# A four-layer kernel on 8 cores: statistics, low parts, filler products and small loads moved to other places in their queues

## The chip, the cores and the metric

The kernel runs on the 8 cores of one Trainium2 chip, each core on 2 of 16 batches; no core waits for another. The metric is the device time in microseconds of the slowest core. A profiled execution gives one trace, read here on its slowest core, core 1.

## What is computed

The reference applies four residual layers to `x` (16 x 256 x 512), with a context `ctx` of the same shape. Of each layer only the form matters here:

```python
x = x + tanh(g_xattn[0]) * long_conv(ctx, ctx, layernorm(x), taps, D)     # mixing
x = x + tanh(g_ffn[0])   * (shared_mlp + top2_of_8_experts)(layernorm(x))  # experts
x = x + tanh(g_xattn[1]) * cross_attention(layernorm(x), ctx, mask)        # attention
x = x + tanh(g_ffn[1])   * mlp_of_group(layernorm(x))                      # last mlp
```

In `long_conv`, for each of 32 heads of 8 rows, the products `k_i * v_j` of all row pairs are convolved causally with the head's filter of 512 taps, `D` times the product is added, and the result is multiplied with the query row and summed. In the experts each token goes through a shared MLP and the two experts with the greatest softmax value of a router.

## The kernel before, in words

Each core holds 4 row tiles of 128 x 512 (`x`). Five engines run lists of instructions of their own, in order: SyncE (`sp`, only DMAs), GpSimd (`pool`), ScalarE (`act`, also some DMAs), TensorE (`pe`) and VectorE (`dve`). They meet at semaphores (`wait_ge`, `then_inc`), and a wait holds up everything behind it in the same list. Between mixing and experts, and between experts and attention, all engines wait for one another. Matrix products of high accuracy are made from a high part (a rounded copy, by ScalarE) and a low part (the difference, by DVE or GpSimd): three products replace one.

**Mixing** (`mix_phase`, from line 136). Two row tiles are normalised (`statistics(0)`, `normalise(0)`), transposed by TensorE (`turn`), and copied to `qq` by ScalarE. SyncE loads the 32 filters into a zero-padded tile `pad`; DVE adds `D` to its first tap; the tile is written to memory as `taps_pad` (line 202) and read back per head as a skewed 128 x 512 matrix (`skew`, ten slots, line 207). Per head `h`, TensorE multiplies the skewed matrix with products of context rows (`convolve`, line 396, eight instructions), which GpSimd (`products`) and ScalarE (`squares`, line 310) make for four heads at a time. DVE multiplies with the queries (`gate`, lines 517 to 522) and adds halves (`half`, line 530); GpSimd adds quarters (line 288); after every four heads TensorE sums (`sums`, line 413 and on) and ScalarE copies (`oc`, line 359). Beside this GpSimd makes low parts (`split`), one behind the quarter of each head in `PIECES`: two of the mask, three of the projection weights (`w_lo`), four of the context rows (`cr_lo`). `w_raw` lies in `gu_raw`; so ScalarE waits for the three `w_lo` (line 367, after the copy of group 4) before it issues the four loads of the first expert pair's gates into `gu_raw` (line 369). `squares(7)`, for heads 28 to 31, comes behind it in ScalarE's list. After head 31 TensorE makes four key products (line 469), which wait for all low parts, with the last `sums` and the second `rows_back` (transposes of the result, line 425) between them. DVE adds those rows to `x`, normalises, and TensorE turns the last two tiles; ScalarE and DVE make `zhi`, `zlo`. DVE also makes the first gates' low part `gu_lo` (line 575, four instructions), after which SyncE loads pair 1's gates (line 225).

**Experts** (`moe_phase`). TensorE makes the router's products, then `gate_up(0)`; after its first gate product it waits for ScalarE's copy of the router's result (line 734) and turns it (line 833). ScalarE's list begins with a wait for pair 1's gates (`gu_in`), their four high parts (line 725) and two key high parts (line 721), and then that copy. DVE makes pair 1's low parts (`gate_low(1)`, line 922), then routes (lines 884 to 908). SyncE's list: the down weights (line 635), the load of pair 2's gates once pair 1's low parts are there (line 640), twelve copies of key parts to memory (line 112), the router's rows `cw_rows` (line 671) and their copies `cwb` to all partitions (line 658). GpSimd multiplies the hidden rows of pairs 1 to 4 with `cwb` (line 708). Pair 2's high parts (line 725) come behind ScalarE's high part of the first of these.

**Attention** (`attention_phase`, `ffn_phase`). SyncE issues loads of a bias, a mask column and two mask tiles (lines 1090 to 1093), then the fills of the score operands (`fill`, line 1084), two DMAs per unit. TensorE makes the value products of the second batch (line 131), then the score products of unit 0 (line 1373), one query product (line 121) between each two; DVE takes maxima (line 1432) and TensorE turns them (line 1334).

## Time and profile before

| what | us |
|---|---|
| median of 3 runs (lowest, highest) | 427.33 (427.22, 429.27) |
| the profiled execution's own time | 425.75 |
| its span on core 1, the slowest | 424.0 |
| spans of the 8 cores | 418.3 to 424.0 |
| busy on core 1: TensorE, DVE, GpSimd, ScalarE | 366.9, 267.1, 185.7, 176.5 |

On core 1, mixing reaches to 90.9 us, the experts to 230, attention and the last MLP to the end. Busy time says how long an engine's instructions ran; it doesn't say who was waited for. TensorE is busy for 87% of the span, so what counts is where it stands still and at which of its two clock levels it runs (1.00 is full, 0.50 half).

### The profile page before, as it was taken

What the parts mean: (1) busy time and instruction counts of PE and PEld (TensorE: products, weight loads), DVE (VectorE), ACT (ScalarE), POOL (GpSimd) and SP (SyncE); (2) the same over time, 40 slices, a digit from 0 to 9 for tenths busy, and PEclk for the clock granted to TensorE, in tenths of its full rate; (3) what the DMA queues carried; (4) which work ended last, traced back from release to release, by engine and by line L of the source; (5) the groups of instructions that cost most, each with busy time, mean ns of one, the idle gap of its engine ahead of it and who ended that gap; (6) DMA issues with size and microseconds to landing.
All of it is one profiled execution on the core that took longest, in us unless ns stands there. A gap on an engine that the chain in (4) does not pass through costs nothing. (4 is left out here: it accounts for less than half of the span.)

```text
span 424.0 us, 5439 instructions; the slowest of 8 cores (418.3 to 424.0 us)
## 1 busy us (share of the span) xinstructions
PE 366.9 (87%) x1756; PEld 253.1 (60%) x1756; DVE 267.1 (63%) x462; ACT 176.5 (42%) x318; POOL 185.7 (44%) x186
## 2 busy tenths in 40 slices
PE   0599997959999999999995699999898999359796
PEld 0499896847888888888884434433232323247585
DVE  4578687887336370735456247888689866378572
ACT  2251310654224332403214116888577777327070
POOL 3347886248003130312103218723479973336631
PEclk9999999979999999999999655599799999959899
DMA  5999993053943767302013722879963341355041
GB/s 147 172 265 232 231 259 116 9 216 88 360 107 117 174 190 230 102 2 74 0 76 99 200 62 65 202 192 279 242 183 91 108 128 54 91 229 177 22 149 49
DMA packets 28304, 61.37 MB, mean 145 GB/s; under 512 B 5094, under 2 KB 5222, under 8 KB 27504
## 3 DMA queue, kind: packets, MB, share of 16 engines
q1 hardware_dynamic: 26404, 56.20, 47.7%
q10 hardware_dynamic: 1872, 4.82, 3.8%
q8 instruction: 14, 0.23, 0.2%
q14 instruction: 14, 0.11, 0.1%
HBM read 51.75 MB, written 9.61 MB: 145 GB/s over the span
## 5 line engine op out<-in xcount | busy, mean ns | idle before, releaser
L1432 DVE TENSOR_REDUCE att_nmax<-att_psS 128x1 f32<-128x512 f32 x128 | 80.5, 683 | 22.0 <-PE att_psS L1373 22.0
L1306 ACT ACTIVATE att_pt<-att_psB 128x512 f32<-128x512 f32 x128 | 70.3, 602 | 25.1 <-PE att_psB L1384 16.7
L1373 PE MATMUL att_psS<-att_qk 56*128 56x512 f32 x128 | 59.9, 552 | 8.8 <-DVE att_nmax L1432 4.8
L1384 PE MATMUL att_psB<-att_qk 56*128 56x512 f32 x128 | 56.2, 522 | 1.9 <-ACT att_pt L1306 1.9
L708 POOL TENSOR_TENSOR moe_hid<-moe_hid,cwb 128x512 f32<-128x512 f32 x12 | 19.1, 1591 | 83.7 <-DVE moe_hid L935 59.7
L1373 PEld LDWEIGHTS att_psS<-att_qk 56*128 56x128 f32 x128 | 25.2, 221 | 49.8 <-DVE att_nmax L1432 25.2
L396 PE MATMUL mix_psY<-mix_kv,mix_skew 128*128 128x288 f32 (+3 forms) x256 | 46.2, 339 | 4.5 <-DMA mix_skew<-taps_pad 4.5
L396 PEld LDWEIGHTS mix_psY<-mix_kv,mix_skew 128*128 128x128 f32 x256 | 42.3, 199 | 9.1 <-issue 4.8
L1205 POOL TENSOR_TENSOR att_qk<-att_mrow,ident 4x512 fp32r<-4x512 f32 x32 | 33.0, 1031 | 32.6 <-ACT att_mrow L1265 31.4
L935 DVE TENSOR_TENSOR moe_hid<-moe_psU,moe_act_g 128x512 f32<-128x512 f32 x15 | 10.4, 690 | 49.7 <-issue 29.6
L765 ACT ACTIVATE moe_act_g<-moe_psG 128x512 f32<-128x512 f32 x15 | 9.0, 599 | 59.1 <-PE moe_psG L808 59.1
L1326 PE MATMUL att_psO<-att_pt,att_va 128*32 128x512 f32 x224 | 31.4, 637 | 0.9 <-ACT att_pt L1306 0.5
L1384 PEld LDWEIGHTS att_psB<-att_qk 56*128 56x128 f32 x128 | 23.9, 207 | 10.5 <-issue 5.8
L288 POOL TENSOR_TENSOR mix_zq<-mix_zs 128x176 f32<-128x176 f32 x32 | 18.4, 580 | 21.9 <-DVE mix_zs L530 21.7
L1519 POOL TENSOR_TENSOR ffn_dn_lo<-ffn_dn_raw,ffn_dn_hi 128x512 fp32r<-128x512 f32 x12 | 19.3, 1643 | 10.6 <-ACT ffn_dn_hi L1539 10.6
L517 DVE TENSOR_TENSOR mix_z<-mix_psY,mix_qq 128x256 f32<-128x256 f32 x32 | 13.6, 424 | 15.9 <-PE mix_psY L396 13.7
L807 PE MATMUL moe_psD<-moe_dn_lo,moe_h_hi 128*128 128x512 f32 x48 | 19.2, 399 | 0.0
L806 PE MATMUL moe_psD<-moe_dn_hi,moe_h_hi 128*128 128x512 f32 x48 | 18.9, 394 | 0.0
L808 PE MATMUL moe_psD<-moe_dn_hi,moe_h_lo 128*128 128x512 f32 x48 | 18.8, 392 | 0.0
L1656 DVE TENSOR_TENSOR ffn_gu_lo<-ffn_gu_raw,ffn_gu_hi 128x1024 fp32r<-128x1024 f32 x12 | 17.5, 1488 | 0.4 <-ACT ffn_gu_hi L1526 0.3
L530 DVE TENSOR_TENSOR mix_zs<-mix_psW,mix_z 128x352 f32<-128x352 f32 x32 | 16.3, 513 | 0.0
L806 PE MATMUL moe_psG<-zhi,gu_hi 128*128 128x512 f32 x36 | 14.3, 397 | 0.0
(303 smaller groups left out, 834.8 us busy)
## 6 DMA issues: line engine op xcount, KB each, us to landing
mix_skew<-taps_pad SPq DMA_DIRECT2D x32, 256.0 KB, 11.0
att_qk<-att_lay SPq DMA_DIRECT2D x32, 224.0 KB
gu_raw<-in_moe_gu SPq DMA_DIRECT2D x4, 1536.0 KB, 9.3
ffn_gu_raw<-in_ffn_gu SPq DMA_DIRECT2D x16, 256.0 KB, 6.5
ffn_gu_raw<-in_ffn_gu SPq DMA_DIRECT2D x8, 512.0 KB, 6.6
moe_dn_raw<-in_moe_dn SPq DMA_DIRECT2D x5, 768.0 KB, 4.3
cwb<-cw_rows SPq DMA_DIRECT2D x12, 256.0 KB
att_lay<-moe_k_hi SPq DMA_DIRECT2D x8, 256.0 KB, 7.7
```

Of the source, the lines that this page charges most:

```text
L396: mm = pe.matmul(psY[h % 3][:, lag * PAIRS:LB * PAIRS], skew[:, h % SKEWS, lag * P:(lag + 1) * P], kv[:, g % 2, h % QUAD, 0:LB - lag, :].r ...
L708: pool.tensor_tensor(hid[:, j % 2, :], hid[:, j % 2, :], cwb[:, u % 2, c, :], ALU.mult).then_inc(hid2_ok, 1)
L806: pe.matmul(o, w_hi, x_hi, start=first, stop=False)
L807: pe.matmul(o, w_hi, x_lo, start=False, stop=False)
L808: return pe.matmul(o, w_lo, x_hi, start=False, stop=last)
L1205: pool.tensor_tensor(maxrow(u, j).rearrange("p (k c) -> p k c", k=LB), mrow[rows, u % 2, :].unsqueeze(1).broadcast_to((MAXROWS, LB, P)), i ...
L1306: act.activation(pt[:, e % PTS, k, 1 - j, :], psB[(8 * e + i) % 3][:], ACT.Exp).then_inc(exp_ok, 1)
L1326: mm = pe.matmul(psOut(g)[2 * HD * h:2 * HD * (h + 1), :], va[:, b, k, h0 + h, :], pt[:, (2 * g + h // 2) % PTS, k, h % 2, :], start=(k == ...
L1373: pe.matmul(psS[n % 3][:], operand(u, j, 0)[:, cols], operand(u, j, 1), start=True, stop=True).then_inc(s_ok, 1)
L1384: pe.matmul(psB[n % 3][:], operand(e, 1 - j, 1)[:, cols], operand(e, 1 - j, 0), start=True, stop=True).then_inc(b_ok, 1)
L1432: dve.tensor_reduce(nmax[:, u % 2, j * P // 2 + k:j * P // 2 + k + 1], psS[n % 3][:], AX.X, ALU.max, negate=True).then_inc(max_ok, 1)
L1519: pool.tensor_tensor(part("dn_lo", e)[:, k, :], raw("dn", e)[:, k, :], part("dn_hi", e)[:, k, :], ALU.subtract).then_inc(dnlo_ok, 1)
```

## The change

What it does, by place:

- Mixing, start: the filters come also as an input laid out with zeros on both sides (`taps_wide`), and the skewed matrices of heads 0 to 3 (`EARLY`) are read from it at once. `D`, which it lacks, is added by DVE to the skewed matrix with a flipped identity (`early`). The two tiles of second rows get their statistics after gate 2 and are normalised after gate 3, and are turned after heads 4 and 5, not 1 and 2.
- Mixing, low parts: `PIECES` puts the three `w_lo` behind heads 24 to 26 and the four `cr_lo` behind heads 27 to 30.
- Mixing, end: `rows_back(1)` stands three products earlier; DVE waits for the last quarter, makes only two of the four `gu_lo`, and `low(0)` stands ahead of `add_rows(1)`; TensorE gets 8 and 6 spare products.
- Experts: the other two `gu_lo` open DVE's list, then routing, then pair 1's low parts; the load of pair 1's gates moves from mixing's SyncE list to this one, behind the down weights and behind a wait for all four `gu_lo`; TensorE gets 16 spare products at its end (`WARM`).
- Attention: bias and mask column are loaded from ScalarE's queue, the two mask tiles behind the second four fills; DVE's product with the mask column stands at unit 1.

```diff
--- before.py
+++ after.py
@@ -140,8 +140,9 @@
 
     PADW = L + P
     SKEWS = 10
+    EARLY = 4
     HALF = MH // KC
-    PIECES = (6, 9, 12, 14, 16, 18, 20, 22, 24)
+    PIECES = (5, 9, 24, 25, 26, 27, 28, 29, 30)
     RING = 4
     BEHIND = 3
     x, ident, mhalf, th, xn_tiles = m["x"], m["ident"], m["mhalf"], m["th"], None
@@ -155,7 +156,7 @@
     with ExitStack() as ctx:
         sb = lambda n, sh, dt=F32: ctx.enter_context(nc.sbuf_tensor(f"mix_{n}", sh, dt))
         ps = lambda n: ctx.enter_context(nc.psum_tensor(f"mix_{n}", [P, 512], F32))
-        pad = sb("pad", [MH, PADW]); skip = sb("skip", [MH, 1])
+        pad = sb("pad", [MH, PADW]); skip = sb("skip", [MH, 1]); flip = sb("flip", [P, P]); skips = sb("skips", [P, EARLY])
         cT = sb("cT", [P, MH, LB, SLOTW])
         kv = sb("kv", [P, 2, QUAD, LB, PAIRS])
         skew = sb("skew", [P, SKEWS, L])
@@ -177,7 +178,7 @@
         psK = psY[2:] + psY
 
         ident_zero = sem("ident_zero"); gains_in = sem("gains_in")
-        pad_zero = sem("pad_zero"); taps_in = sem("taps_in"); skip_in = sem("skip_in"); pad_ok = sem("pad_ok"); pad_out = sem("pad_out")
+        pad_zero = sem("pad_zero"); taps_in = sem("taps_in"); skip_in = sem("skip_in"); pad_ok = sem("pad_ok"); pad_out = sem("pad_out"); flip_zero = sem("flip_zero"); flip_ok = sem("flip_ok"); skips_in = sem("skips_in"); early_ok = sem("early_ok")
         x_in = [sem(f"x_in{t}") for t in range(ROWT)]; c_in = [sem(f"c_in{i}") for i in range(4)]
         skew_in = [sem(f"skew_in{i}") for i in range(SKEWS)]
         z_zero = sem("z_zero"); w_zero = sem("w_zero"); bn_ok = sem("mix_bn_ok"); mv_ok = sem("mix_mv_ok"); vare_ok = sem("mix_vare_ok"); rstd_ok = sem("mix_rstd_ok")
@@ -197,6 +198,13 @@
         def _(sp):
             sp.dma_start(pad[:, P - 1:P - 1 + L], d["taps"]).then_inc(taps_in, 16)
             sp.dma_start(skip[:], d["skip"]).then_inc(skip_in, 16)
+            sp.dma_start(skips[:], bass.AP(tensor=d["skip"].tensor, offset=0, ap=[[0, P], [1, EARLY]])).then_inc(skips_in, 16)
+
+            def skewed(h, source):
+                sp.dma_start(skew[:, h % SKEWS, :], bass.AP(tensor=source.tensor, offset=h * PADW, ap=[[1, P], [1, L]])).then_inc(skew_in[h % SKEWS], 16)
+
+            for h in range(EARLY):
+                skewed(h, d["taps_wide"])
             sp.wait_ge(pad_zero, 2)
             sp.wait_ge(pad_ok, 1)
             sp.dma_start(taps_pad, pad[:]).then_inc(pad_out, 16)
@@ -204,8 +212,8 @@
             for h in range(MH):
                 if h >= SKEWS:
                     sp.wait_ge(conv_ok, h - SKEWS + 1)
-                sp.dma_start(skew[:, h % SKEWS, :], bass.AP(tensor=taps_pad.tensor, offset=h * PADW, ap=[[1, P], [1, L]])
-                             ).then_inc(skew_in[h % SKEWS], 16)
+                if h >= EARLY:
+                    skewed(h, taps_pad)
 
                 if h in (2, 5, 7):
                     context(sp, {2: 1, 5: 2, 7: 3}[h])
@@ -221,8 +229,6 @@
             for b in range(BC):
                 sp.dma_start(m["mbc"][:, b, :], d["mask"][b:b + 1, :].broadcast_to((P, L))).then_inc(s["mb_in"], 16)
             sp.dma_start(m["bqk"][:], d["b_qk"]).then_inc(s["bqk_in"], 16)
-            sp.wait_ge(s["gulo_ok"], LB)
-            sp.dma_start(m["gu_raw"][:], d["moe_gu"][1]).then_inc(s["gu_in"], 16)
 
         @block.gpsimd
         def _(pool):
@@ -234,6 +240,10 @@
             pool.wait_ge(ident_zero, 1)
             pool.affine_select(out=ident[:], in_=ident[:], compare_op=ALU.not_equal, fill=1.0, base=0,
                                pattern=[[-1, P]], channel_multiplier=1).then_inc(s["ident_ok"], 1)
+            pool.memset(flip[:], 0.0).then_inc(flip_zero, 1)
+            pool.wait_ge(flip_zero, 1)
+            pool.affine_select(out=flip[:], in_=flip[:], compare_op=ALU.not_equal, fill=1.0, base=1 - P,
+                               pattern=[[1, P]], channel_multiplier=1).then_inc(flip_ok, 1)
 
             def products(g, part=slice(0, QUAD)):
 
@@ -277,7 +287,6 @@
             roots(0)
             for first in range(0, QUAD, 2):
                 products(0, slice(first, first + 2))
-            roots(1)
             products(1)
             pool.memset(r_hi[:].bitcast(F32), 0.0).then_inc(r0_ok, 1)
             pool.memset(r_lo[:].bitcast(F32), 0.0).then_inc(r0_ok, 1)
@@ -290,6 +299,8 @@
                     products(h // QUAD + 2)
                 if h in PIECES:
                     split(PIECES.index(h))
+                if h == 1:
+                    roots(1)
                 if h == HALF + 8:
                     roots(2)
             roots(3)
@@ -389,7 +400,10 @@
                 g = h // QUAD
                 pe.wait_ge(kv_ok, 2 * (h // 2 + 1) if g == 0 else 2 * (g + 2))
                 pe.wait_ge(sq_ok, g + 1)
-                pe.wait_ge(skew_in[h % SKEWS], 16 * (h // SKEWS + 1))
+                if h < EARLY:
+                    pe.wait_ge(early_ok, h + 1)
+                else:
+                    pe.wait_ge(skew_in[h % SKEWS], 16 * (h // SKEWS + 1))
                 if h >= 3:
                     pe.wait_ge(z_ok, 3 * (h - 2))
                 for lag in range(LB):
@@ -440,8 +454,8 @@
                 turn(n, psQ[n], qt_ok, qq_ok, 0)
             for h in range(MH):
                 convolve(h)
-                if h in (1, 2):
-                    turn(h + 1, psQ[h - 1], qt_ok, qq_ok, 2 * h)
+                if h in (4, 5):
+                    turn(h - 2, psQ[h - 4], qt_ok, qq_ok, 2 * BC)
                 if h >= QUAD - 1 + BEHIND and (h - BEHIND) % QUAD == QUAD - 1:
                     sums((h - BEHIND) // QUAD)
                 if h == HALF + 4:
@@ -457,8 +471,6 @@
                 b, j = divmod(i, KC)
                 if i == 2:
                     sums(MH // QUAD - 1)
-                if i == 3:
-                    rows_back(1)
                 if i < BC * KC - 1:
                     pe.wait_ge(z_ok, 3 * (MH - 2 + i))
                 else:
@@ -467,9 +479,19 @@
                 for k in range(KC):
                     for first, wt, y in ((True, w_hi, cr_hi), (False, w_hi, cr_lo), (False, w_lo, cr_hi)):
                         mm = pe.matmul(psK[i][:], wt[:, 1, k, cols], y[:, b, k, :], start=(k == 0 and first), stop=(k == KC - 1 and wt is w_lo))
+                    if i == 2 and k == 0:
+                        rows_back(1)
                 mm.then_inc(kp_ok, 1)
+
+            def spare(n):
+                for _ in range(n):
+                    pe.matmul(psO[:], cr_hi[:, 0, 0, 0:P], cr_hi[:, 0, 0, :], start=True, stop=True)
+
+            pe.wait_ge(x1_ok, BC * KC)
+            spare(8)
             for n in range(2, ROWT):
                 turn(ROWT + n, psZ[n], zt_ok, s["kraw_ok"], n)
+            spare(6)
 
         @block.vector
         def _(dve):
@@ -546,18 +568,33 @@
             dve.wait_ge(taps_in, 16)
             dve.wait_ge(skip_in, 16)
             dve.tensor_tensor(pad[:, P - 1:P], pad[:, P - 1:P], skip[:], ALU.add).then_inc(pad_ok, 1)
+            def early(h):
+
+                if h == 0:
+                    dve.wait_ge(flip_ok, 1)
+                    dve.wait_ge(skips_in, 16)
+                dve.wait_ge(skew_in[h], 16)
+                dve.scalar_tensor_tensor(out=skew[:, h, 0:P], in0=flip[:], scalar=skips[:, h:h + 1], in1=skew[:, h, 0:P],
+                                         op0=ALU.mult, op1=ALU.add).then_inc(early_ok, 1)
+
             statistics(0)
             normalise(0)
-            statistics(1)
-            normalise(1)
+            early(0)
             dve.memset(mq[:, 3, :].bitcast(F32), 0.0).then_inc(mones_ok, 1)
             dve.memset(mkr[:, 3, :].bitcast(F32), 1.0).then_inc(mones_ok, 1)
+            early(1)
             dve.wait_ge(z_zero, 1)
             dve.wait_ge(w_zero, 2)
             for h in range(MH):
                 gate(h)
                 if h >= 1:
                     half(h - 1)
+                if h < 2:
+                    early(h + 2)
+                if h == 2:
+                    statistics(1)
+                if h == 3:
+                    normalise(1)
                 if h == HALF:
                     dve.wait_ge(rhi_ok, 1)
                     dve.wait_ge(r0_ok, 2)
@@ -570,12 +607,13 @@
                 if h == HALF + 10:
                     normalise(2)
             half(MH - 1)
-            for k in range(LB):
+            dve.wait_ge(quarter_ok, MH)
+            for k in range(LB // 2):
                 dve.wait_ge(s["guhi_ok"], k + 1)
                 dve.tensor_tensor(m["gu_lo"][:, k, :], m["gu_raw"][:, k, :], m["gu_hi"][:, k, :], ALU.subtract).then_inc(s["gulo_ok"], 1)
+            low(0)
             add_rows(1)
             statistics(3)
-            low(0)
             normalise(3)
             low(1)
             low(2)
@@ -622,6 +660,7 @@
         first_ok = sem("moe_first_ok"); km_ok = sem("km_ok"); khi_ok = sem("khi_ok"); klo_ok = sem("klo_ok")
         block = ctx.enter_context(nc.Block())
         CHUNKS = MU * FC
+        WARM = 16
         TILES = BC * KC
 
         last_gates = lambda a: a.rearrange("p k f -> p (k f)")[:, 0:TILES * L].rearrange("p (t l) -> p t l", t=TILES)
@@ -633,6 +672,8 @@
         @block.sync
         def _(sp):
             sp.dma_start(dn_raw[:], d["moe_dn"][0]).then_inc(dn_in, 16)
+            sp.wait_ge(gulo_ok, LB)
+            sp.dma_start(gu_raw[:], d["moe_gu"][1]).then_inc(gu_in, 16)
             sp.wait_ge(s["mrow_out"], 16 * 2)
 
             def gates(u):
@@ -874,6 +915,9 @@
             for j in range(KC):
                 project(j)
             values(1)
+            pe.wait_ge(hid_ok, CHUNKS)
+            for i in range(WARM):
+                pe.matmul(psU[i % 2][:], m["cr_hi"][:, 0, 0, 0:P], m["cr_hi"][:, 0, i % KC, :], start=True, stop=True)
 
         @block.vector
         def _(dve):
@@ -924,8 +968,9 @@
             for j in range(CHUNKS + 1):
                 u, c = divmod(j, FC)
                 if j == 0:
+                    gate_low(0, range(LB // 2, LB))
+                    route()
                     gate_low(1, range(LB))
-                    route()
                 if j < CHUNKS:
                     dve.wait_ge(silu_ok, j + 1)
                     dve.wait_ge(up_ok, j + 1)
@@ -1087,10 +1132,6 @@
 
         @block.sync
         def _(sp):
-            sp.dma_start(bv[:], d["b_v"].broadcast_to((P, C))).then_inc(bv_in, 16)
-            sp.dma_start(mcol[:], d["mask_t"]).then_inc(mc_in, 16)
-            for b in range(BC):
-                sp.dma_start(mden[:, b, :], bass.AP(tensor=d["mask"].tensor, offset=b * L, ap=[[0, GH], [FOLD, L // FOLD], [1, FOLD]])).then_inc(md_in, 16)
             sp.wait_ge(s["mlay_out"], 16 * 2 * 2 * BC)
             for u in range(SLOTS // 2):
                 fill(sp, u)
@@ -1104,6 +1145,8 @@
             spill_second(0)
             for u in range(SLOTS // 2, SLOTS):
                 fill(sp, u)
+            for b in range(BC):
+                sp.dma_start(mden[:, b, :], bass.AP(tensor=d["mask"].tensor, offset=b * L, ap=[[0, GH], [FOLD, L // FOLD], [1, FOLD]])).then_inc(md_in, 16)
 
             def load(n):
 
@@ -1249,6 +1292,8 @@
 
         @block.scalar
         def _(act):
+            act.dma_start(bv[:], d["b_v"].broadcast_to((P, C))).then_inc(bv_in, 16)
+            act.dma_start(mcol[:], d["mask_t"]).then_inc(mc_in, 16)
             act.activation(m["first"][:], m["lowest"][:], ACT.Exp).then_inc(first_ok, 1)
             act.activation(bqs[:], m["bqk"][:, 0:KC], ACT.Copy, scale=1.0 / HD ** 0.5).then_inc(bqs_ok, 1)
 
@@ -1407,8 +1452,6 @@
         def _(dve):
             dve.memset(nmax[:], 0.0).then_inc(nmax_zero, 1)
             dve.wait_ge(nmax_zero, 1)
-            dve.wait_ge(mc_in, 16)
-            dve.tensor_scalar(mcg[:], mcol[:], th[:, 2:3], None, ALU.mult).then_inc(mcg_ok, 1)
 
             def invert(g):
                 dve.wait_ge(den_in, 16 * (g + 1))
@@ -1421,6 +1464,9 @@
                 dve.tensor_tensor(rden[:], rden[:], mden[:, g * GH // AH, :], ALU.mult).then_inc(rden_ok, 1)
 
             for u in range(UNITS):
+                if u == 1:
+                    dve.wait_ge(mc_in, 16)
+                    dve.tensor_scalar(mcg[:], mcol[:], th[:, 2:3], None, ALU.mult).then_inc(mcg_ok, 1)
                 for i in range(8):
                     k, j = divmod(i, 2)
                     n = 8 * u + i
@@ -1763,6 +1809,7 @@
     common = {
         "taps": a["L0_xattn_ssm_kernel"],
         "skip": a["L0_xattn_D"].reshape(MH, 1),
+        "taps_wide": np.pad(a["L0_xattn_ssm_kernel"], ((0, 0), (P - 1, 1))),
         "router": a["L0_ffn_router"].reshape(4, P, NE).transpose(1, 0, 2),
         "moe_gu": np.concatenate([gate, up], 2).reshape(MU, 4, P, 2 * MF).transpose(0, 2, 1, 3),
         "moe_dn": down.reshape(MU, FC, P, L).transpose(0, 2, 1, 3),
```

## Rows read from the trace of the kernel before

**Rows 1.** The timeline of mixing's start: start us, us, engine, line, operation [idle before]

```profile
9.70 1.94 PE L435 MATMUL mix_psQ<-ident,mix_xn 128*128 128x128 f32 x8 [9.70 <-DVE mix_xn L502]
...
9.95 1.27 DVE L483 BATCH_NORM_STATS2 mix_stats<-x 128x6 f32<-128x512 f32 x2
...
16.11 5.42 PE L396 MATMUL mix_psY<-mix_kv,mix_skew 128*128 128x288 f32 x16 [4.46 <-DMA mix_skew<-taps_pad]
...
21.56 0.42 DVE L517 TENSOR_TENSOR mix_z<-mix_psY,mix_qq 128x256 f32<-128x256 f32 x1 [1.59 <-PE mix_psY L396]
```

**Rows 2.** The timeline of TensorE in the middle and late heads

```profile
49.65 0.70 PE L413 MATMUL mix_psQ<-mix_zq,ident 128*128 128x256 f32 x2 [0.86 <-POOL mix_zq L288]
...
66.82 2.75 PE L396 MATMUL mix_psY<-mix_kv,mix_skew 128*128 128x288 f32 x16
```

**Rows 3.** The timeline of GpSimd and ScalarE in the late heads

```profile
58.73 2.56 ACTq L369 DMA_DIRECT2D gu_raw<-in_moe_gu  x3
...
61.34 0.42 ACT L310 ACTIVATE mix_kv<-mix_cT 128x256 f32<-128x256 f32 x1 [1.67 <-issue]
...
67.73 1.27 POOL L270 TENSOR_TENSOR cr_lo<-cwb,cr_hi 128x512 fp32r<-128x512 f32 x1
...
72.16 0.56 POOL L288 TENSOR_TENSOR mix_zq<-mix_zs 128x176 f32<-128x176 f32 x1 [1.98 <-DVE mix_zs L530]
```

**Rows 4.** The timeline at the end of mixing

```profile
76.79 0.48 PE L469 MATMUL mix_psY<-cr_hi,w_hi 128*128 128x512 f32 x1
...
78.62 4.08 DVE L575 TENSOR_TENSOR gu_lo<-gu_raw,gu_hi 128x768 fp32r<-128x768 f32 x4
...
80.20 0.70 PE L413 MATMUL mix_psW<-mix_zq,ident 128*128 128x256 f32 x2 [0.41 <-POOL mix_zq L288]
```

**Rows 5.** The timeline at the start of the experts

```profile
91.03 1.56 ACT L725 ACTIVATE moe_gu_hi<-gu_raw 128x768 fp32r<-128x768 f32 x2
...
91.10 0.77 PE L806 MATMUL moe_psD<-zhi,r_hi 128*128 128x512 f32 x1 [1.98 <-PEq L155]
...
91.89 7.50 DVE L922 TENSOR_TENSOR moe_gu_lo<-gu_raw,moe_gu_hi 128x768 fp32r<-128x768 f32 x4 [1.28 <-ACT moe_gu_hi L725]
...
92.71 0.63 ACT L721 ACTIVATE moe_k_hi<-cwb 128x512 fp32r<-128x512 f32 x1
...
96.59 0.59 ACT L734 ACTIVATE moe_lgT<-moe_psD 8x512 f32<-8x512 f32 x1 [1.26 <-PE moe_psD L808]
```

**Rows 6.** The timeline of SyncE, DVE, GpSimd and TensorE in the first expert pairs

```profile
99.47 0.33 SPq L640 DMA_DIRECT2D gu_raw<-in_moe_gu  x1
...
106.45 0.19 DVE L908 TENSOR_TENSOR moe_cw<-moe_pick,moe_rden 128x32 f32<-128x32 f32 x1
...
111.47 1.51 SPq L671 DMA_DIRECT2D cw_rows<-moe_lgT  x1
...
128.39 2.55 POOL L708 TENSOR_TENSOR moe_hid<-moe_hid,cwb 128x512 f32<-128x512 f32 x2 [23.92 <-DMA cwb<-cw_rows]
...
134.34 2.91 DVE L922 TENSOR_TENSOR gu_lo<-gu_raw,gu_hi 128x768 fp32r<-128x768 f32 x2
...
138.59 0.40 PE L806 MATMUL moe_psG<-zhi,gu_hi 128*128 128x512 f32 x1
```

**Rows 7.** Windows: length, busy us by engine, TensorE clock, DMA share, GB/s

```profile
86.00:88.00 2.00, 0.00 (x0) 0.00 (x0) 1.74 (x7) 0.25 (x1) 0.70 (x1) 1.00 0.97 399
...
96.00:97.00 1.00, 1.00 (x5) 0.81 (x4) 1.00 (x1) 0.41 (x1) 1.00 (x2) 0.67 0.00 0
```

**Rows 8.** The timeline at the start of attention

```profile
232.29 0.34 SPq L1090 DMA_DIRECT2D att_bv<-in_b_v  x1
...
234.54 1.85 SPq L1084 DMA_DIRECT2D att_qk<-att_lay  x4
...
240.52 0.80 PE L1373 MATMUL att_psS<-att_qk 56*128 56x512 f32 x2 [3.59 <-DMA att_qk<-att_lay]
...
253.41 0.41 PE L1334 MATMUL att_psM<-ident,att_nmax 128*68 128x128 f32 x1
```

## The prediction

> **What bounds the kernel now.** I read the cores first: the time is the slowest core's, core 1, in the table above. Then the slices of the span and the timeline of TensorE, to see where it stops, because a stretch in which it never stops passes every delay on. There are four places. Mixing starts late: two transposed row tiles are done at 11.6 us, then TensorE idles 4.46 us for the first skewed filter, and the first head is multiplied at 16.11 [rows 1]. From there to 76 us it runs nearly without a gap; one that this change touches is 0.86 us [rows 2]. The join of mixing and experts has short gaps and runs at half clock until 96.4 us. From the turned router result (99.3) to 227 us, in the experts, TensorE never waits; the page's slices show 9 tenths or more all through. Attention starts with a chain SyncE, fill, first product: 232.29 to 240.52 [rows 8].
>
> **The sum goes against the profiled execution**, 425.75 us (span 424.0 and 1.75 around it); the median of the runs shown is 427.33, 1.6 above. I write "frame" for times of this trace with only the delay under discussion added.
>
> **Part 1, the head of mixing.** Four filters come straight from an input laid out with its zeros; the write of the padded rows and the read after it no longer stand before head 0. TensorE can begin it right after the transposes, at 11.6; the copies add 1 MB to queues that already carry 1.4 MB, so I take 12.2 (bounds 11.6 and 13.5). That brings it 3.9 us forward. DVE's four small products are hidden in its idle time before the first gate. But the second rows' statistics now stand behind gate 2 and their normalising behind gate 3, in DVE's order. Counting from the start of head 0: gate 1 begins at +5.45 [rows 1], gate 2 with a half before it ends at 7.85, half 1 at 8.3, two statistics (1.27, and 0.5 for the rest) at 10.0, gate 3 and half 2 at 11.3, the first normalised tile at 11.85. TensorE asks for that tile after head 4, at 9.1 (two heads at 2.6, three at 1.3). It waits 2.85 us, and what follows comes 3.1 later than now. Net: -0.8. Bounds: -3.9, if the wait is hidden; +1.7, if that pause also costs half clock.
> Of the later filters, number 4 still needs the padded rows. Their write lands after 5.7 us by the page's list of DMAs; with the early copies before it, later. It is wanted at 20.0; I cost it at nothing because the wait for the tile stands right behind. The Trainium skill, "DMA: Bandwidth & Descriptors", section "Queues, rings and completion order", says that each DMA engine takes a queue's descriptors in ring order; no row here shows it.
>
> **Part 2, the middle.** The gap of 0.86 us came from GpSimd holding a quarter sum while it waited for a high part; that piece is moved away: -0.9.
>
> **Part 3, the late heads.** This is the first large cost. GpSimd's low parts of the weights move from heads 12 to 16 to heads 24 to 26. ScalarE waits for all three before it issues the four first gate loads (line 367), and its squares of the last four heads stand behind that wait, in order. Today the squares are done at 61.8, and head 28 starts at 68.1, the second of two heads in the row at 66.82 [rows 2]. Afterwards: the quarter of head 26 is added at 72.16 to 72.7, a low part takes 1.27 [rows 3], so the wait ends at 73.95; four issues take 1.6 to 2.95 [rows 3], the square 0.45: head 28 starts at about 76.2. Then heads and low parts (1.75 per head on GpSimd, against 1.3 on TensorE) run to the last low part of the context rows, at 87.1, and the key products wait for it; they start at 76.79 now [rows 4]. The last sums, 80.20 now, start at 89.9 in the frame: +9.7.
> Clock: an idle 2.0 us before 91.1 was followed by half clock until 96.4 [rows 5, 7]. It lasted 5.3 us, so it costs up to 2.6 each time. Here TensorE stands still for 8 us before head 28 and 3 before the keys. Head 28 and the transposes take 2.1 more, the key products 2.3 more: +4.4. The second rows go back three products after the sums rather than six, and meet ScalarE's copy: -0.7. The spare products (8 and 6) fill pauses; at 0.23 each they end with the vector work that they stand beside, and cost nothing. DVE's new wait for the last quarter is hidden under the key products. Mixing in all: -0.8 - 0.9 + 9.7 + 4.4 - 0.7 = +11.7 (bounds +4.2 and +15).
>
> **Part 4, the start of the experts.** The second large cost. Call the block's start T (90.9 now; all engines begin just after it [rows 5]). The load of expert pair 1's gates was issued in mixing and was there at T. Now SyncE issues it only once all four low parts of pair 0 are made, and two of them move here. Step by step:
> - DVE's two low parts beside GpSimd's mask products cost 1.87 each (7.50 for four [rows 5]): T+3.4.
> - The load, 1.5 MB, starts behind the down weights. At the 399 GB/s of [rows 7], reached while such a load runs, it takes 3.9; with the down weights ahead of it and latency I take 6.4: T+10. The page's median for such loads, 9.3, is the upper bound.
> - ScalarE waits for it at the head of its list. Then come four high parts and two key high parts, 2 x 1.56 + 2 x 0.63 = 4.4, and only then the copy of the router's result, 0.6, begun at 96.59 now [rows 5]: done at T+15.0 instead of T+6.3.
> - TensorE needs that copy after its first gate: it turns the result at T+15.1, now at 99.3, T+8.4. Routing ends at 106.64 [rows 6], 7 us after the turn: T+22.1.
> - Only then does DVE make the four low parts of pair 1, 4.1 where GpSimd is idle [rows 4]: T+26.2.
> - SyncE's load for pair 2 waits for them; it is issued at T+8.6 now. Behind it in the same queue stand twelve copies of the key parts, the router's rows and their repeated copies, 12.0 from the load to the rows' write and 16.9 more until GpSimd has them [rows 6]: T+55.3 instead of T+37.5.
> - GpSimd's factor, ScalarE's high and DVE's low parts of pair 2 follow: 8.9 later (128.39 to 137.25): T+64.2.
> - TensorE asks for pair 2 at T+47.7 now, 138.59 [rows 6]; a slack of 1.4 us is all there is today. So +16.4.
> By then it has been idle for some 7 us, and half clock costs 2.3 more. Experts: +18.7. Low end: the same queue is quicker on other cores by 3 us, +13.4 without the clock; high end with the 9.3 us load: +22. Behind pair 2 the chain repeats with the shift in it.
> The sixteen products at the end of the experts fill the wait for the next block.
>
> **Part 5, attention.** Three small loads, 2.2 us of issues, leave SyncE ahead of the fills (232.29 to 234.54 [rows 8]); ScalarE's 0.8 us of issuing lies before products that it awaits anyway. The fill may still wait for the last spill, so 1.8 of it (0 to 3). The value products run at full clock, but end earlier still before the fill: no gain. Does the full clock last? TensorE idled 3.59 us before the first score products, and between 240.52 and 253.41 each of 18 products took 0.72 [rows 8], twice the 0.36 of later full-clock stretches. Now it would idle about 3. So half clock again. The Trainium skill, "TensorE: Matmul & The Clock Gate", section "HAM oscillation — how this bites in real kernels", says that a wait for a DMA throttles the array and the next stretch starts cold; the trace agrees.
>
> **Sum:** 425.75 + 11.7 + 18.7 - 1.8 = 454.4; the runs' median lies 1.6 over this execution, so I say 455.
>
> **Rivals.**
> - *A shorter queue in the experts.* SyncE's rows path is fast enough, and only ScalarE's late copy counts: 6.7 and 2.6 for the clock, +9.3. Against it: slack is 1.4 and the path is 17.8 later. For it: issue times there depend on traffic. 425.75 + 11.7 + 9.3 - 1.8 = 445.
> - *The write of the padded rows falls behind* the early copies by over 5 us: head 4 waits, 3 to 4 us: 458.
> - *Not slower: the clock stays full.* Place: the pauses above and the first units of attention. From the first score product to the first turned maxima 18 products of 0.72 took 12.9 us [rows 8]; at full clock 6.5, and with unit 1 (DVE then limits at 0.69 a maximum) 8.6 in all. Price: 8.6, 4.4 and 2.3 in the clocks, 2.9 in the head: 18.2. It leaves +10.4, so it decides only where the two queue stalls, 9.7 and 16.4, measure under 16 together. Then the time is 426 or less. Against it: the pauses of 1.98 and 3.59 us [rows 5, 8] were both followed by half clock. Alone, with the stalls as read, it gives 436 to 446.
> - *The change doesn't do what it says*: the waits aren't there, because another instruction made them earlier. I find none in ScalarE's or SyncE's order. Part of the next line.
>
> **Chances.** Forecast (448 to 462) 0.62; short queue 0.12; padded rows late 0.08; full clock with the stalls 0.06; not slower, by clock or absent waits, 0.08; longer than all 0.04. A difference under 0.5% (2.1 us) can't be told from none here. Faster 0.05, same 0.03, slower 0.92. The range goes down to 440 (low ends of parts 3 and 4) and up to 463 (high ends of both).
>
> **What would show it.** Right: an idle of some 8 us before head 28, released by ScalarE's square, and another before the key products; ScalarE idle for about 9 us at the experts' start until the load lands; the first turned result at T+15; TensorE idle for about 7 us before pair 2, with GpSimd waiting for the repeated rows until T+55; head 0 at 12.2 and a 3 us wait for a normalised tile; the first fill 1.8 us nearer to attention's start, at half clock. Wrong: TensorE continuous through heads 24 to 31, or pair 2 entered without a wait; either takes its term out of the sum.

## The result, and the profile after

| | before | changed |
|---|---|---|
| median (lowest, highest), us | 427.27 (426.42, 429.27), 4 runs | 461.89 (460.77, 484.39), 4 runs |
| the profiled execution, its span on core 1 | 425.75, 424.0 | 462.28, 460.6 |
| ratio, 95% interval | | 1.0781 (1.0751 to 1.0811) |

The change makes the kernel slower by 8%: 34.6 us in the medians, 36.6 between the two traces. Where one die ran at a lower clock than the other (the 484.39 us, and cores 4 to 7 in the trace of `u_gates`), that is left out of the ratios and of what follows, though not of the two medians in the table.

To see where the time goes I cut every core's trace at five instructions of TensorE that all kernels have: the first sums (heads 0 to 3), the sixth sums (heads 20 to 23), the first router product (T), attention's first value product, and the end. The first two columns are times from the start of the span, the others are the lengths of the stretches between the cuts, in us. These are the medians over the cores of each kernel's profiled execution (its cores differ: the first sums come at 25.8 to 29.4 us before); the names in the last lines are those of the experiments. The ratio is that of the timed runs.

| kernel | first head | first sums | to sixth sums | to T | T to attention | attention to end | ratio (95%) |
|---|---|---|---|---|---|---|---|
| before | 16.1 | 28.0 | 36.6 | 25.7 | 141.3 | 188.8 | 1 |
| changed | 12.8 | 31.3 | 35.5 | 38.1 | 158.8 | 190.7 | 1.0781 |
| `u_pieces` | 12.9 | 29.1 | 36.6 | 24.4 | 157.6 | 190.6 | 1.0436 (1.0385, 1.0487) |
| `u_gates` | 12.7 | 28.1 | 36.0 | 37.9 | 141.2 | 191.6 | 1.0355 (1.0298, 1.0412) |
| `u_copy` | 12.6 | 29.5 | 35.5 | 38.4 | 158.5 | 190.5 | 1.0758 (1.0703, 1.0814) |
| `u_chain` | 13.1 | 27.5 | 36.5 | 39.0 | 149.6 | 189.3 | 1.0534 (1.0482, 1.0586) |
| `u_rows` | 13.1 | 29.7 | 35.5 | 38.1 | 151.5 | 189.7 | 1.0556 (1.0485, 1.0627) |
| `h_head` | 12.7 | 28.7 | 36.6 | 25.9 | 140.9 | 189.7 | 1.0011 (0.9979, 1.0043) |
| `h_pad` | 14.4 | 28.7 | 36.6 | 25.7 | 141.1 | 190.4 | 1.0008 (0.9982, 1.0034) |
| `h_padstat` | 17.9 | 30.1 | 36.6 | 25.7 | 141.1 | 190.9 | 1.0046 (1.0016, 1.0076) |
| `a_attn` | 16.5 | 28.6 | 36.8 | 25.7 | 142.0 | 190.5 | 1.0024 (0.9999, 1.0050) |
| `a_nowarm` | 15.8 | 28.4 | 36.8 | 25.7 | 141.0 | 188.7 | 0.9976 (0.9951, 1.0001) |
| `b_tail` | 15.0 | 26.9 | 37.4 | 25.3 | 140.0 | 189.1 | 0.9943 (0.9917, 0.9969) |
| `c_best` | 15.0 | 27.6 | 36.0 | 26.2 | 140.0 | 190.2 | 0.9944 (0.9915, 0.9973) |

Two stretches hold the loss: the late heads (25.7 to 38.1) and the experts (141.3 to 158.8). The rows of core 1 after, stretch by stretch. First the start of mixing, in the timeline (start us, us, engine, line, operation, idle before and what ended it):

```profile
2.18 4.73 SPq L204 DMA_DIRECT2D mix_skew<-in_taps_wide  x4
...
7.03 0.54 SPq L210 DMA_DIRECT2D taps_pad<-mix_pad  x1
...
12.84 6.02 PE L410 MATMUL mix_psY<-mix_kv,mix_skew 128*128 128x288 f32 x24 [0.95 <-POOL mix_kv L262]
...
22.95 1.23 DVE L524 TENSOR_SCALAR mix_xn<-x,mix_mv,mix_rstd 128x512 f32<-128x512 f32 x2
...
24.70 2.83 PE L410 MATMUL mix_psY<-mix_kv,mix_skew 128*128 128x288 f32 x8 [3.84 <-DMA mix_skew<-taps_pad]
...
27.32 1.06 PE L449 MATMUL mix_psQ<-ident,mix_xn 128*128 128x128 f32 x4
```

Head 0 starts 3.3 us earlier than in [rows 1] (3.9 were forecast); it waits for GpSimd's products of the context rows, 0.95 us. But the padded rows are written only at 7.03, behind the early copies, and head 4 waits 3.84 us for its filter. The normalised tile, for which I expected that pause, is done at 24.18 and hidden behind it. Head 4 lasts 2.83 us, twice a head's 1.4: the clock is at its lower level. By the sixth sums core 1 is 2.7 us late.

The late heads, the timeline of GpSimd, ScalarE and TensorE:

```profile
76.35 1.26 POOL L283 TENSOR_TENSOR w_lo<-gu_raw,w_hi 128x512 fp32r<-128x512 f32 x1
...
77.64 1.78 ACTq L380 DMA_DIRECT2D gu_raw<-in_moe_gu  x4
...
79.47 0.42 ACT L321 ACTIVATE mix_kv<-mix_cT 128x256 f32<-128x256 f32 x1 [17.06 <-issue]
...
79.98 2.83 PE L410 MATMUL mix_psY<-mix_kv,mix_skew 128*128 128x288 f32 x8 [8.99 <-issue]
...
91.89 1.27 POOL L280 TENSOR_TENSOR cr_lo<-cwb,cr_hi 128x512 fp32r<-128x512 f32 x1
...
93.21 0.50 PE L481 MATMUL mix_psY<-cr_hi,w_hi 128*128 128x512 f32 x1 [3.20 <-POOL cr_lo L280]
...
101.17 1.98 PE L488 MATMUL mix_psO<-cr_hi 128*128 128x512 f32 x8
```

Read it as a chain: the third low part of the weights ends at 77.61, ScalarE issues its four loads at 77.64, its squares follow at 79.47 after 17.06 us without work, and head 28 starts at 79.98 after 8.99 us. The key products wait another 3.20 us for the last low part of the context rows. Two windows show the clock (length, busy us of TensorE, its weight loads, DVE, ScalarE, GpSimd, then the clock):

```profile
80.00:84.00 4.00, 4.00 (x15) 3.67 (x16) 1.15 (x4) 0.15 (x1) 0.00 (x0) 0.50 0.99 258
...
92.00:96.00 4.00, 2.79 (x12) 2.33 (x13) 2.29 (x3) 1.06 (x2) 1.67 (x2) 1.00 0.00 0
```

Half clock after the first pause, full clock after the second. All eight cores make the second pause, 3.20 us long; on five of them the clock stays full, on cores 3, 4 and 7 it is at 0.50 for 3.4 us. The block then starts at 106.04.

The experts, the timeline of ScalarE, TensorE, DVE, SyncE and GpSimd:

```profile
106.08 1.87 DVE L966 TENSOR_TENSOR gu_lo<-gu_raw,gu_hi 128x768 fp32r<-128x768 f32 x2 [0.33 <-PEq L156]
...
107.97 0.33 SPq L676 DMA_DIRECT2D gu_raw<-in_moe_gu  x1
...
117.15 1.57 ACT L766 ACTIVATE moe_gu_hi<-gu_raw 128x768 fp32r<-128x768 f32 x2 [10.89 <-DMA gu_raw<-in_moe_gu]
...
121.13 0.57 ACT L775 ACTIVATE moe_lgT<-moe_psD 8x512 f32<-8x512 f32 x1
...
121.76 0.59 PE L874 MATMUL moe_psD<-ident,moe_lgT 8*128 8x8 f32 x4 [9.81 <-ACT moe_lgT L775]
...
129.07 3.56 DVE L966 TENSOR_TENSOR moe_gu_lo<-gu_raw,moe_gu_hi 128x768 fp32r<-128x768 f32 x4
...
132.70 0.33 SPq L681 DMA_DIRECT2D gu_raw<-in_moe_gu  x1
...
143.05 0.70 SPq L712 DMA_DIRECT2D cw_rows<-moe_lgT  x1
...
161.83 2.52 POOL L749 TENSOR_TENSOR moe_hid<-moe_hid,cwb 128x512 f32<-128x512 f32 x2 [34.86 <-DMA cwb<-cw_rows]
...
170.74 0.76 PE L847 MATMUL moe_psG<-zhi,gu_hi 128*128 128x512 f32 x1 [7.71 <-issue]
```

With the block's start at 106.04 the chain reads: load issued at +1.9 and there at +11.1, turn at +15.7 (8.4 before, 99.32 in the row below, with that block's start at 90.9), next load at +26.7 (8.6 before [rows 6]), rows written at +37.0, repeated rows with GpSimd at +55.8, pair 2 at +64.7 after 7.71 us of standing still. The turn in the timeline of TensorE before:

```profile
99.32 0.41 PE L833 MATMUL moe_psD<-ident,moe_lgT 8*128 8x8 f32 x4
```

Attention's start, the timeline of TensorE and SyncE:

```profile
261.41 3.82 PE L920 MATMUL moe_psU<-cr_hi 128*128 128x512 f32 x16
...
267.08 2.89 SPq L1129 DMA_DIRECT2D att_qk<-att_lay  x4
...
275.63 0.79 PE L1418 MATMUL att_psS<-att_qk 56*128 56x512 f32 x2 [5.47 <-DMA att_qk<-att_lay]
```

The fills are issued at once, 2.2 us nearer to the block's start than in [rows 8], and the first score product still comes 8.6 us after the first value product (8.2 before).

### The profile page after: what moved, and what is told of

Same layout as the page of the kernel before. It is cut to its first block and busy times, and to the rows that moved or that the text cites. A ratio compares the mean times of both kernels' runs of the same rounds, so it can differ in the third digit from the quotient of the medians.

```text
span 460.6 us, 5509 instructions; the slowest of 8 cores (446.5 to 460.6 us)
## 1 busy us (share of the span) xinstructions
PE 376.6 (82%) x1786; PEld 260.8 (57%) x1786; DVE 262.0 (57%) x466; ACT 175.8 (38%) x318; POOL 184.2 (40%) x188
## 5 line engine op out<-in xcount | busy, mean ns | idle before, releaser
L1478 DVE TENSOR_REDUCE att_nmax<-att_psS 128x1 f32<-128x512 f32 x128 | 80.4, 683 | 26.7 <-PE att_psS L1418 26.6
L1418 PE MATMUL att_psS<-att_qk 56*128 56x512 f32 x128 | 58.9, 543 | 12.1 <-DVE att_nmax L1478 6.2
L410 PE MATMUL mix_psY<-mix_kv,mix_skew 128*128 128x288 f32 (+3 forms) x256 | 50.1, 354 | 14.3 <-issue 9.0
L410 PEld LDWEIGHTS mix_psY<-mix_kv,mix_skew 128*128 128x128 f32 x256 | 45.2, 210 | 20.0 <-issue 13.7
L1418 PEld LDWEIGHTS att_psS<-att_qk 56*128 56x128 f32 x128 | 24.8, 218 | 52.6 <-DVE att_nmax L1478 25.9
L980 DVE TENSOR_TENSOR moe_hid<-moe_psU,moe_act_g 128x512 f32<-128x512 f32 x15 | 10.3, 690 | 48.1 <-issue 29.4
L1702 DVE TENSOR_TENSOR ffn_gu_lo<-ffn_gu_raw,ffn_gu_hi 128x1024 fp32r<-128x1024 f32 x12 | 18.5, 1568 | 0.4 <-ACT ffn_gu_hi L1572 0.3
L957 DVE TENSOR_TENSOR moe_h_lo<-moe_hid,moe_h_hi 128x512 fp32r<-128x512 f32 x15 | 10.6, 708 | 13.9 <-ACT moe_h_hi L784 13.8
```

The lines of the kernel that those rows point to most:

```text
L410: mm = pe.matmul(psY[h % 3][:, lag * PAIRS:LB * PAIRS], skew[:, h % SKEWS, lag * P:(lag + 1) * P], kv[:, g % 2, h % QUAD, 0:LB - lag, :].r ...
L1418: pe.matmul(psS[n % 3][:], operand(u, j, 0)[:, cols], operand(u, j, 1), start=True, stop=True).then_inc(s_ok, 1)
L1478: dve.tensor_reduce(nmax[:, u % 2, j * P // 2 + k:j * P // 2 + k + 1], psS[n % 3][:], AX.X, ALU.max, negate=True).then_inc(max_ok, 1)
```

## Experiments

The `u_` kernels undo or move one thing in the changed kernel; `h_`, `a_`, `b_` and `c_` put one part into the kernel before.

**`u_pieces`**: GpSimd's pieces back at their places.

```diff
-    PIECES = (5, 9, 24, 25, 26, 27, 28, 29, 30)
+    PIECES = (6, 9, 12, 14, 16, 18, 20, 22, 24)
```

> The changed kernel with GpSimd's pieces back at heads 6, 9, 12 to 24 and nothing else undone. Theory (ScalarE waits for the three low parts of the weights, and its gate loads and squares stand behind): the wait of 9.0 us before head 28 and the 3.2 us before the key products go, and the half clock from 78 to 84.5 with them; in the changed trace the last sums came 13.2 us later than the head of mixing explains, so the time falls by 11 to 13, from 461.9 to about 450, and head 28 follows head 27 without a gap. Rival A (DVE's heads, not ScalarE, set the pace there): the gap before head 28 stays at over 3 us and the time falls by less than 5. Rival B (given back later: the experts' load of pair 1 and its queue take up what mixing gains): mixing ends 13 earlier and the total falls by less than 8.

445.0 us, ratio 1.0436: 14.7 under the changed kernel by the ratios ((1.0781 - 1.0436) x 427), 16.9 by the medians, and both waits are gone. From the sixth sums to T it is 24.4 us on every core instead of 38.1, so 13.7 is the late heads' share. It costs 1.1 in the middle, where the old gap is back. Neither rival holds. The theory's cause is shown; its size, 11 to 13 us expected, was put too low by 2 or more.

**`u_gates`**: the experts' gate work back: all four `gu_lo` and the load of pair 1 in mixing, pair 1's low parts ahead of routing.

```diff
# SyncE, end of mixing
+            sp.wait_ge(s["gulo_ok"], LB)
+            sp.dma_start(m["gu_raw"][:], d["moe_gu"][1]).then_inc(s["gu_in"], 16)
# SyncE, start of the experts
-            sp.wait_ge(gulo_ok, LB)
-            sp.dma_start(gu_raw[:], d["moe_gu"][1]).then_inc(gu_in, 16)
# DVE, end of mixing
-            for k in range(LB // 2):
+            for k in range(LB):
# DVE, experts
-                    gate_low(0, range(LB // 2, LB))
-                    route()
                     gate_low(1, range(LB))
+                    route()
```

> The changed kernel with the experts' gate work as before: four low parts of pair 0 and the load of pair 1's gates in mixing, pair 1's low parts ahead of routing. Theory (late load, ScalarE's copy behind it, SyncE's queue behind that): the turned router result comes about 8 us after the block's start rather than 15.7, GpSimd has the repeated rows at about 38 rather than 55.8, and TensorE enters pair 2 with under 1 us of wait; the time falls by 17 to 20, to about 443. Rival A (the block is slow for another reason: its cold start or the spare products): pair 2 is still waited for by over 4 us and the time falls by less than 12. Rival B (the four low parts in mixing make its end longer by as much as 4 us): the fall is 13 to 16.

Ratio 1.0355, 18.2 under the changed kernel. T to attention is 141.2 us on cores 0 to 2 and 141.5 on core 3, against 158.8: the 17.6 comes from here, and the end of mixing doesn't get longer (37.9 against 38.1). The edit moves the load, two low parts and the order of routing together; the next three experiments separate the links. The timeline of core 0, which reaches T at 99.31:

```profile
104.96 0.41 PE L874 MATMUL moe_psD<-ident,moe_lgT 8*128 8x8 f32 x4
...
133.31 2.56 POOL L749 TENSOR_TENSOR moe_hid<-moe_hid,cwb 128x512 f32<-128x512 f32 x2 [20.57 <-DMA cwb<-cw_rows]
```

The turn needs no wait (the router ran at full clock here, so it comes at T+5.7), and the rows are there at T+34.0. Together, `u_pieces` and `u_gates` take 14.7 and 18.2 of the 33.4 us that the ratio of 1.0781 amounts to.

**`u_copy`**: one of ScalarE's instructions moved.

```diff
             act.activation(m["first"][:], m["lowest"][:], ACT.Exp).then_inc(first_ok, 1)
+            act.wait_ge(lgt_ok, 1)
+            act.activation(lgT[:], psD[1][0:NE, :], ACT.Copy).then_inc(lgs_ok, 1)
             act.wait_ge(gu_in, 16)
             gate_high(1, (0, 1))
             k_high(0)
             gate_high(1, (2, 3))
             k_high(1)
-            act.wait_ge(lgt_ok, 1)
-            act.activation(lgT[:], psD[1][0:NE, :], ACT.Copy).then_inc(lgs_ok, 1)
```

> The changed kernel with one thing moved: ScalarE copies the router's result ahead of its wait for pair 1's gates, not behind four of the high parts. Theory (two stages in a row, each late for its own reason): the turn comes at about 5 us after the block's start instead of 15.7 and routing ends near 13, but pair 1's low parts still wait for a load that lands at 11 and are done near 17, so SyncE issues the load of pair 2 at 17 to 18 instead of 26.7, and its queue of twelve key copies and the rows still stands behind it: pair 2 starts at 55 to 56 instead of 64.7. The time falls by 8 to 10, to about 453. Rival A, the shorter queue of the prediction (only the late copy counts and SyncE's path is fast enough): TensorE runs on without a wait at pair 2 and the time falls by 16 or more. Rival B (only the load counts): it falls by under 3.

458.79 us, ratio 1.0758: 1.0 under the changed kernel, within the interval. By its number that is rival B, but the trace says something else. The timeline of ScalarE on core 0, with T at 103.43:

```profile
106.45 0.59 ACT L770 ACTIVATE moe_lgT<-moe_psD 8x512 f32<-8x512 f32 x1 [3.00 <-PE moe_psD L849]
114.41 1.58 ACT L766 ACTIVATE moe_gu_hi<-gu_raw 128x768 fp32r<-128x768 f32 x2 [7.37 <-DMA gu_raw<-in_moe_gu]
...
122.11 0.21 ACT L798 ACTIVATE moe_ex<-moe_lg 128x32 f32<-128x32 f32 x1
```

The copy comes early, but routing needs ScalarE a second time, for the exponent, and that still stands behind the load. I had overlooked it; the experiment moved half of what it should.

**`u_chain`**: the same, and the exponent ahead of the load too.

```diff
             act.activation(lgT[:], psD[1][0:NE, :], ACT.Copy).then_inc(lgs_ok, 1)
+            act.wait_ge(sm_ok, 2)
+            act.activation(ex[:], lg[:], ACT.Exp).then_inc(exp_ok, 1)
             act.wait_ge(gu_in, 16)
...
-                if j == 0:
-                    act.wait_ge(sm_ok, 2)
-                    act.activation(ex[:], lg[:], ACT.Exp).then_inc(exp_ok, 1)
```

> The changed kernel with ScalarE's copy of the router's result and its exponent, the second step of routing that it makes, both ahead of the wait for pair 1's gates. In the run with the copy alone moved, the exponent still stood behind the load, at 18.9 us after the block's start, and routing ended no earlier. Theory (each link adds: ScalarE's order, the load, SyncE's queue): routing ends at 11 to 13 after the start, not 23; pair 1's low parts, for a load that lands at 11, are done at 16 to 17, SyncE issues the load of pair 2 at about 17, and the key copies and rows end 9 to 10 earlier than in the changed kernel: GpSimd has the repeated rows at 45 to 48, pair 2 starts at 54 to 57 instead of 64.7, with a wait of 5 to 8; the time is 8 to 10 under the changed kernel's, ratio to before about 1.057. Rival A (ScalarE's order alone counts): no wait at pair 2 and 16 or more under. Rival B (the load alone counts): under 3.

450.51 us, ratio 1.0534: 10.6 under the changed kernel by the ratio, 9.2 from T to attention (149.6 against 158.8). The timeline of SyncE, TensorE and GpSimd on core 5, where the block starts at 106.97:

```profile
124.35 0.33 SPq L681 DMA_DIRECT2D gu_raw<-in_moe_gu  x1
...
129.24 0.79 PE L846 MATMUL moe_psG<-zhi,gu_hi 128*128 128x512 f32 x1 [7.18 <-ACT moe_act_g L805]
...
151.40 2.54 POOL L749 TENSOR_TENSOR moe_hid<-moe_hid,cwb 128x512 f32<-128x512 f32 x2 [22.34 <-DMA cwb<-cw_rows]
```

The load for pair 2 is issued at +17.4 and the rows are there at +44.4, both about as expected. The place of the remaining wait is not: TensorE stands still for 7.18 us inside pair 0 (6.2 to 7.8 over the cores), for ScalarE's first activation. That one now stands behind the load, the high parts and two key high parts, for which ScalarE waits for GpSimd, 1.74 and 2.52 us. Pair 2 is entered without a wait, or with one of 0.75 us on core 3. The size is the theory's, the last wait another. Rival A, the shorter queue of the prediction, is out: 8.4 us (149.6 less 141.2) stay when ScalarE's routing steps are early. What stays is a wait inside pair 0 and not at pair 2, though, so this run doesn't price SyncE's queue; the next one does.

**`u_rows`**: on SyncE the router's rows go ahead of the key copies (which share a buffer with the repeated rows, hence the wait).

```diff
             gates(2)
-            for b in range(BC):
-                for j in range(KC):
-                    sp.wait_ge(klo_ok, KC * b + j + 1)
-                    spill(sp, lay, s, k_hi, k_lo, b, 1, j)
...
                     sp.wait_ge(cw_out, 16)
+                    sp.wait_ge(klo_ok, BC * KC)
                     weights(1)
                     weights(2)
+                    for b in range(BC):
+                        for j in range(KC):
+                            sp.wait_ge(klo_ok, KC * b + j + 1)
+                            spill(sp, lay, s, k_hi, k_lo, b, 1, j)
```

> The changed kernel with one thing moved: on SyncE the router's rows and their repeated copies go ahead of the twelve copies of the key parts. Theory (the queue is a link of its own): the rows are written at about 28.5 us after the block's start rather than 37.0, GpSimd has the repeated rows at 44 to 47 rather than 55.8, and TensorE, which asks for pair 2 at 57, hardly waits; the 7.7 us of wait and about 1 us of half clock go: 6 to 9 less, near 454. The wait for the turned result stays at 9 to 10 us. Rival (the queue's order doesn't matter, because the rows' landing is set by traffic): GpSimd still waits until after 52 and the time falls by under 3.

450.21 us, ratio 1.0556: 9.6 under the changed kernel, 7.3 of it from T to attention (151.5). The timeline of TensorE and GpSimd on core 0, T at 103.93:

```profile
119.49 0.59 PE L875 MATMUL moe_psD<-ident,moe_lgT 8*128 8x8 f32 x4 [9.84 <-ACT moe_lgT L776]
...
147.38 2.54 POOL L750 TENSOR_TENSOR moe_hid<-moe_hid,cwb 128x512 f32<-128x512 f32 x2 [22.69 <-DMA cwb<-cw_rows]
```

The rows are there at T+43.5, the wait for the turn stays, and pair 2 is entered without one, on all eight cores. So the queue's order is a link by itself.

**`h_head`**: the head of mixing alone, put into the kernel before (early filters, DVE's products on them, statistics behind gate 2, turns behind heads 4 and 5; that part of the diff unchanged).

> The kernel before with the head of mixing alone changed: four early filters, DVE's products on them, the second rows' statistics behind gate 2, their normalising behind gate 3, their turns behind heads 4 and 5. Theory from the changed trace (the padded rows' write stands behind the four early copies): head 0 starts at about 12.8, head 4 waits 3 to 4 us for its filter and then runs at half clock, and head 7 comes 3 to 4 us later than before; at the middle 2.7 of it is left, so the time is 2 to 4 above the kernel before, ratio 1.005 to 1.009. Rival (in the whole change it came from the moved pieces or from chance in the transfers): head 4 waits under 1 us and the time is within 1 of before or below it.

Ratio 1.0011: the same as before. Head 4 waits for its filter on five of eight cores, 0.91 to 2.64 us, and five wait for the normalised tile, 0.49 to 1.53 us. The first sums come at 28.7; over the seven kernels with this head the mean of that column is 29.1, over the five with the old head 27.9. So the mechanism is there, but its price over all cores is about 1 us by these means, a difference that the cores of one kernel exceed among themselves (25.8 to 29.4 before), and the timed runs show none. It is not the 2 to 4 that I had taken from core 1 of the changed trace. By its waits neither theory nor rival holds, by its time the rival does.

**`h_pad`**: the same with the padded rows written first.

```diff
-            for h in range(EARLY):
-                skewed(h, d["taps_wide"])
             sp.wait_ge(pad_zero, 2)
             sp.wait_ge(pad_ok, 1)
             sp.dma_start(taps_pad, pad[:]).then_inc(pad_out, 16)
+            for h in range(EARLY):
+                skewed(h, d["taps_wide"])
```

> As the last, with the padded rows written ahead of the four early copies. Theory: the write is issued near 4.3 us, heads 4 and on have their filters at about 16 as before, and the wait that the prediction named comes up instead: after head 4 TensorE waits for the normalised tile, until about 24 us, some 1 to 3 us. The early filters are issued 1 to 3 us later, so head 0 starts at 13 to 14.5. The time is 0.5 to 2.5 less than with the early copies first, within 1.5 of the kernel before. Rival (half clock is what costs): the pause still ends in half clock and the time is the same within 0.7 as with the early copies first.

Ratio 1.0008, no different from `h_head`. No core waits 0.4 us or more for a padded filter any more, and every core does for the tile (1.23 to 1.64 us), as the theory says. The time didn't fall by the 0.5 to 2.5 us expected. The rival's number holds, the same time within 0.7, but not its reason: no core is at half clock after that pause. On core 7 (timeline of SyncE and TensorE):

```profile
3.91 0.31 SPq L208 DMA_DIRECT2D taps_pad<-mix_pad  x1
...
13.19 0.33 SPq L195 DMA_DIRECT2D mix_cT<-in_ctx_t  x1
...
26.56 0.66 PE L451 MATMUL mix_psQ<-ident,mix_xn 128*128 128x128 f32 x4 [1.37 <-DVE mix_xn L518]
```

This is the wait that the prediction named. But look at SyncE, which goes on only when the write has landed: 9.3 us after it was issued, with the early copies behind it and not ahead. Over the eight cores it takes 7.9 to 9.3 here, 8.7 to 11.0 in `h_head` behind those copies, and 4.7 to 5.9 in the kernel before, without them. The first place in the queue saved it about 1 us and didn't protect it.

**`h_padstat`**: the same, with the statistics and the turns where they were.

> As the last, and DVE's statistics and normalising of the second rows ahead of the first gate, the turns behind heads 1 and 2, as in the kernel before: what is left is four early filters behind the padded write. Theory: neither wait is there, TensorE runs from head 0 at 13 to 14.5 (16.1 before) without a pause over 0.7 us, and the time is 1.5 to 3 less than before, ratio 0.993 to 0.9965. Rival (the start is given back, since GpSimd's products or the context's landing hold heads 4 to 11): head 11 comes within 0.7 us of before, and the time is the same.

Ratio 1.0046 (1.0016 to 1.0076): slower by about 2 us, where 1.5 to 3 us less were expected. Theory and rival both miss. The timeline of DVE on core 5:

```profile
14.54 3.27 DVE L517 TENSOR_SCALAR mix_xn<-x,mix_mv,mix_rstd 128x512 f32<-128x512 f32 x2 [0.81 <-POOL mix_rstd L270]
17.73 0.33 DVE L570 SCALAR_TENSOR_TENSOR mix_skew<-mix_flip,mix_skips,mix_skew 128x128 f32<-128x128 f32 x1
```

DVE's product on filter 0 stands behind the normalising of the second rows, which here ends at 17.7; head 0 starts at 17.9 in the median, later than the 16.1 of before, after a wait of 4.5 to 4.9 us for that product on every core. Early filters are of no use while DVE normalises the second rows first. The other way round, the product on filter 0 ahead of that work and the statistics left where they were, was not run.

**`a_attn`** and **`a_nowarm`**: attention's edits alone, with and without the sixteen products at the experts' end.

```diff
-            pe.wait_ge(hid_ok, CHUNKS)
-            for i in range(WARM):
-                pe.matmul(psU[i % 2][:], m["cr_hi"][:, 0, 0, 0:P], m["cr_hi"][:, 0, i % KC, :], start=True, stop=True)
```

> The kernel before with attention's edits alone and the sixteen products at the end of the experts. In the changed trace attention took 193.6 us instead of 191.7 from its start, and the block began 5.6 us after the values' last product instead of 4.5. Theory A (a transfer issued at the start of a block lands late whatever the order; the fill landed 8.3 us after it was issued, 6.0 before): the fill gains nothing, and the sixteen products hold the block's end by 1 more: the time is 1 to 3 above before. Theory B, the prediction's (fill 1.8 nearer): 1 to 2.5 below before; the changed trace's 8.3 us was the traffic of that execution. The fill's landing, counted from the block's start, tells: over 8 by A, near 6.4 by B.

> The kernel before with attention's edits alone, without the sixteen products at the experts' end. Theory: those products end last in the block and hold the next one's start by 1.1 us (91.9 instead of 90.8 from pair 2's first activation to attention, on all cores); without them it is 90.8 again, and the fills and the rest of attention take the same as before within 0.7, so the time is within 1 of the kernel before, ratio 0.998 to 1.001. Rival (the fills do come earlier once nothing else moves): from attention's start to the first score product 5.5 to 6.5 on most cores, not 7.4, and the ratio is 0.995 to 0.997.

Ratios 1.0024 and 0.9976. T to attention is 142.0 with the products and 141.0 without: they cost 1 us there (over the cores 141.2 to 142.5 against 140.7 to 141.4). The medians of the timed runs differ by 2.1, 428.55 and 426.44; the other 1 us lies behind attention's start (190.5 and 188.7), where kernels without either edit differ as much. From attention's start to its first score product the median is 7.4 before, 7.7 and 7.8 here: the fill gains nothing from being issued 2.2 us earlier, and the rival of `a_nowarm` is out. So is theory B of `a_attn`, the prediction's.

**`b_tail`**: mixing's end alone (`rows_back(1)` three products earlier, `low(0)` ahead of `add_rows(1)`, the 8 and 6 spare products).

> The kernel before with mixing's end alone changed: the second rows back three products earlier, the first low part ahead of the rows' addition, 8 and 6 spare products. In the run that put GpSimd's pieces back, the way from the sixth sums to the block's start was 24.4 us on all cores, 25.7 before. Theory: that 1.3 us is this edit alone, so it is 24.4 here too and the time falls by 1 to 1.6, ratio about 0.997. Rival (it came from the two low parts of the gates that left mixing): it stays over 25.2 here and the time is the same within 0.5.

425.14 us against 427.96, ratio 0.9943: more than expected. From the sixth sums to T it gains 0.4 and not 1.3, so the rest of that in `u_pieces` goes with the low parts that left mixing, as the rival has it. But T to attention is 140.0 on all eight cores, 1.3 less, which neither theory has (before, the cores take 140.7 to 141.5). The windows of core 1, which reaches T at 88.33:

```profile
88.00:92.00 4.00, 3.67 (x16) 3.07 (x17) 2.87 (x2) 3.72 (x7) 3.78 (x5) 1.00 0.57 201
92.00:96.00 4.00, 4.00 (x21) 3.09 (x20) 4.00 (x3) 1.19 (x4) 4.00 (x3) 1.00 0.00 0
```

Full clock, where the kernel before ran at half from 91.1 until 96.7 [rows 7: 0.67 in the last window]. The spare products, in the timeline of TensorE on the same core:

```profile
83.09 1.98 PE L474 MATMUL mix_psO<-cr_hi 128*128 128x512 f32 x8
...
86.11 1.64 PE L474 MATMUL mix_psO<-cr_hi 128*128 128x512 f32 x6
```

TensorE has nothing else to do there, so they are the likely cause of the full clock; the two other edits of the tail were not run without them. The pattern is the same in every trace: the eight kernels with this tail enter the block at full clock on all cores, the six without it at half clock on all cores.

**`c_best`**: `b_tail`, and pieces that neither hold the quarter of head 15 nor the gate loads.

```diff
-    PIECES = (6, 9, 12, 14, 16, 18, 20, 22, 24)
+    PIECES = (6, 9, 12, 16, 17, 20, 21, 24, 25)
```

> The kernel before with mixing's end changed and GpSimd's pieces at heads 6, 9, 12, 16, 17, 20, 21, 24, 25: none stands ahead of the quarter of head 15, none as late as to hold ScalarE's gate loads. Theory (the two useful parts add): the 0.9 to 1.1 us gap in the middle goes, 35.5 to 35.9 from the first sums to the sixth instead of 36.6, and 24.4 from there to the block's start: 2 to 2.6 under before, ratio about 0.995. Rival (a gap of one engine is filled by the next wait): the first stretch stays 36.6 or the second grows by as much, and only the end's 1.3 is gained.

Ratio 0.9944, the same as `b_tail`. The middle takes 36.0 instead of 36.6 before (37.4 in `b_tail`), and the next stretch 26.2 instead of 25.3. The timeline of TensorE on core 5:

```profile
69.32 0.66 PE L435 MATMUL mix_psQ<-ident,mix_xn 128*128 128x128 f32 x4 [0.95 <-DVE mix_xn L510]
70.73 0.66 PE L435 MATMUL mix_psQ<-ident,mix_xn 128*128 128x128 f32 x4 [0.75 <-DVE mix_xn L510]
```

TensorE comes to the normalised tiles earlier and now waits for the second one too, on all eight cores (0.75 us); in `b_tail` and before it waits only for the first. The rival holds. `b_tail`, the smaller edit, is the version to keep: it beats both kernels.

## Why the prediction was right, and where its steps were not

455 was forecast and 461.9 measured, inside 440 to 463, by the two large mechanisms named, the late heads and the experts. It is 1.1 us from the upper end: three smaller steps failed, two of them towards a longer time, and two terms in the experts were wrong against each other. Step by step, on core 1 where a trace was the basis:

- **Late heads, +9.7 + 4.4 - 0.7 = +13.4.** Measured +12.4 (38.1 against 25.7), of which `u_pieces` gives 13.7 to the pieces; the tail's gains make the difference. The chain over ScalarE's wait is shown. The second of the two clock terms (2.3 before the keys) failed on core 1: after a pause of 3.20 us the window reads 1.00. On three other cores of the eight the same pause was followed by half clock, so whether this term is paid differs from core to core. The waits themselves were a little longer than put down: GpSimd's third low part ended 1.0 us later than forecast (77.61, less the 2.7 that the stretch began late, against 73.95).
- **Experts, +16.4 + 2.3 = +18.7.** Measured +19.6 on core 1, and 17.5 over the cores; in this are the sixteen products' 1.0, which the prediction had at nothing, and the 1.3 less that goes with the full clock at the join. Every link came within about 1 us of its forecast: turn +15.7 (15.1), next load +26.7 (26.2), repeated rows +55.8 (55.3), pair 2 +64.7 (64.2). Two terms inside were wrong and met: the load took 9.2 us rather than 6.4, nearly its upper bound of 9.3, and DVE's two low parts at the start took 1.87 us together, not each. That is luck. `u_chain` and `u_rows` show ScalarE's order and SyncE's queue as links, worth 9.2 and 7.3 us. Each, undone alone, took the wait at pair 2 away and left an earlier one: 9.84 us for the turn in `u_rows`, 7.18 inside pair 0 in `u_chain`. Both undone together, with the load left late, was not run.
- **The short-queue rival (445).** Its price for ScalarE's late steps, 9.3, is what `u_chain` measured (9.2), but its claim that nothing else counts fell: 8.4 us stayed there, and SyncE's queue alone was worth 7.3 in `u_rows`.
- **Head of mixing, -0.8.** This step failed. Core 1 was 3.8 us later at the first sums (2.7 at the sixth, after 1.1 gained in the middle). The padded rows' write, costed at nothing "because the wait for the tile stands right behind", was the longer of the two waits: the rival at 458 happened beside the forecast. Over all cores it is worth about 1 us at most, and `h_head` can't be told from no change, so most of the 3.8 belongs to this execution: the first sums come at 31.3 in it, and at 27.5 to 29.7 in the six other kernels with this head.
- **Middle, -0.9.** Measured -1.1, and `u_pieces` undoes it.
- **Attention, -1.8.** This step failed: +1.9 on core 1. The first score product came 0.4 us later in its stretch (8.6 against 8.2), where 1.8 less was forecast, and `a_attn` and `a_nowarm` gained nothing from the fills either. The other 1.5 lies inside what attention takes on one kernel or another without its edits (188.8 to 190.9). The sixteen products, which the prediction had filling a wait, cost their 1.0 ahead of this stretch. Why a fill that is issued 2.2 us earlier lands no earlier stays open.
- **Spare products, 0.** This step failed on the good side: the prediction gave them no effect on the clock, and in `b_tail` the clock stays up over the join and the experts take 1.3 less.
- **The clock.** On core 1 half clock followed the pauses of 3.84, 8.99, 9.81, 7.71 and 5.47 us (windows 24 to 30, 75 to 84, 116 to 125, 167 to 173 and 273 to 310 us read 0.50), and not the one of 3.20. The rule that the prediction took from the Trainium skill, "TensorE: Matmul & The Clock Gate", section "HAM oscillation — how this bites in real kernels", that a wait for a DMA lets the array start cold, agrees with the two of these that waited for DMAs (3.84 and 5.47).
- **Readings.** Two low parts at 1.87 each are 3.7 us, not 3.4, and routing's 99.3 to 106.64 is 7.3, not 7. The 4.1 us of [rows 4] weren't taken "where GpSimd is idle": two of its quarter sums ran beside them, 1.79 us from 78.35. With GpSimd idle the four took 3.56. Half clock before lasted until 96.7, not 96.4: the window from 96 to 97 reads 0.67. None of them moves the sum by more than 0.5.

Between the traces 28.6 us were forecast and 36.6 measured. The parts' errors: +4.6 at the head, +3.7 in attention, +0.9 in the experts, -1.0 in the late heads and -0.2 in the middle, 8.0 in all.

## What to carry to other kernels

Before an instruction is moved, list everything that stands behind it on its engine and behind each engine that waits for it: here three low parts, moved by some ten heads, cost 14 us through ScalarE's list, and one load, with the low parts beside it, cost 17 us through ScalarE's list and SyncE's. Undoing one link of such a chain gives back only that link, and the wait appears at the next one, so an experiment has to move all of an engine's steps in the chain (`u_copy` moved one of two). Products without use in an idle stretch of TensorE can pay if they hold the clock for the block behind them (`b_tail`, with two small moves beside them, gained 0.6%); where they end last in a block, as in `a_attn`, they delay the next one instead.

## What the runs showed of the hardware

- With fourteen products without use, 3.6 us in all, and two small moves beside them, the granted clock stayed at 1.00 over the join of two blocks (`b_tail`, all cores), where it had been 0.50 for the next block's first 5.6 us on core 1. From T to attention it is 140.0 us on every core, 1.3 less in the median.
- The same pause of 3.20 us in the changed kernel was followed by 1.00 on five cores and by 0.50, for 3.4 us, on three.
- A write of 80 KB issued ahead of four copies of 256 KB took 7.9 to 9.3 us over the cores of `h_pad` (6.4 to 7.9 in `h_padstat`, with the same order), against 4.7 to 5.9 in the kernel before. The prediction had cited the Trainium skill, "DMA: Bandwidth & Descriptors", section "Queues, rings and completion order", for descriptors being taken in ring order; here the write was first in its queue and late all the same. Behind the four copies (`h_head`) it took 8.7 to 11.0, so the traffic beside it set more of its time than its place did.
- The fill at attention's start took 8.6 us from its issue to its product when issued at once, and 6.0 when issued 2.25 us later [rows 8]; over the cores of `a_attn` and `a_nowarm` the product came no earlier either. Why is not shown.
- Two instructions of normalising took 3.27 us in `h_padstat`, where GpSimd works for 3.0 us of the time, and 1.23 in the changed kernel, where it works for 0.8; that is a likely cause, which no run here isolates.
- DVE's four low parts of one pair took 7.50 us beside GpSimd's products with two inputs [rows 5] and 3.56 in the changed kernel, where GpSimd waits for the repeated rows.
